# Counting source degrees in the first two blocks, issuing setup transfers from two engines, and dealing the dense work 48, 52, 48, 48

### What is the reference?

```python
edge_index = jnp.stack([src, dst])
h = jnp.maximum(_layernorm(x, axis=-1), 0.0)
x = x + _L0_gnn_ref(h, src, dst, ...)      # the dense half of this layer is what SHARES deals out
...
def _L3_gnn_ref(features, W, b, edge_index):
    h = features @ W.T + b
    src, dst = (edge_index[0], edge_index[1])
    msgs = jnp.take(h, dst, axis=0)
    agg = jax.ops.segment_sum(msgs, src, num_segments=n)
    deg = jax.ops.segment_sum(jnp.ones((src.shape[0],), h.dtype), src, num_segments=n)
    return jnp.where(deg[:, None] > 0, agg / deg[:, None], jnp.zeros_like(agg))
```

### What does the change do?

Two groups of dense work change stage (49, 51 becomes 48, 52 for `positions` and `lookup`). The 17 weight matrices stay with ScalarE's queue and the 20 small transfers (bias columns and rows) go behind the lists in SyncE's. The copy of the edge attributes, 10 pieces, is issued by SyncE and ScalarE in turn. The histogram gets a class of its own: the source halves are made in block 1 with groups 0 to 3, groups 4 and 5 are in block 2, groups 6 to 10 in block 3, and 11 to 49 in `positions`. The branch for unsorted keys works in 8 pieces instead of 5; the keys given are sorted and it isn't entered.

```diff
-SHARES = (49, 51, 48, 48)
+SHARES = (48, 52, 48, 48)
...
-    def load(self, act):
+    def load_matrices(self, act):
         for k, (_, ap, part) in enumerate(self.mats):
             act.dma_start(self.raw[:, k, :], ap[part * D:(part + 1) * D, :]).then_inc(self.s_in, 16)
+    def load_columns(self, sp):
         for k, (_, ap, part) in enumerate(self.cols):
-            act.dma_start(m.COL[:, k:k + 1], ...).then_inc(self.s_in, 16)
+            sp.dma_start(m.COL[:, k:k + 1], ...).then_inc(self.s_in, 16)
...
+class SourceCounts:
+    def halves(self, dve):
+        nc, src = self.nc, self.lists.any_src
+        dve.wait_ge(self.lists.s_src, 16)
+        nc.vector.tensor_scalar(self.i32[0][:], src[:], 8, None, ALU.logical_shift_right).then_inc(self.s_any, 1)
+        nc.vector.tensor_scalar(self.i32[1][:], src[:], self.low - 1, None, ALU.bitwise_and).then_inc(self.s_any, 1)
+        dve.wait_ge(self.s_any, 2)
+        nc.vector.tensor_copy(self.hi[:], self.i32[0][:]).then_inc(self.s_any, 1)
+        nc.vector.tensor_copy(self.lo[:], self.i32[1][:]).then_inc(self.s_any, 1)
+        dve.wait_ge(self.s_io, 2)
+        nc.vector.tensor_copy(self.io_lo16[:], self.io_lo[:]).then_inc(self.s_16, 1)
+        nc.vector.tensor_copy(self.io_hi16[:], self.io_hi[:]).then_inc(self.s_16, 1)
...
+    def one_hots_step(self, dve):
+        def body(i, u, has):
+            f = Flow(dve, has)
+            p = u % 2
+            f.after(self.s_hm, i - 2)
+            for c in range(TILE):
+                t = bass.ds(i * TILE + c, 1)
+                nc.vector.tensor_scalar(self.oh_lo[p][:, c, :], self.io_lo16[0:EP, :], self.lo[:, t], None, ALU.is_equal)
+                last = nc.vector.tensor_scalar(self.oh_hi[p][:, c, :], self.io_hi16[0:EP, :], self.hi[:, t], None, ALU.is_equal)
+            last.then_inc(self.s_oh, 1)
...
 def order_edges(nc, m, a, weights, lists, counts):
     # block 1
                 lists.load(sp, a)
+                weights.load_columns(sp)
             def _(act):
-                weights.load(act)
+                weights.load_matrices(act)
             def _(pool):
                 weights.constants(pool)
+                counts.numbers(pool)
             def _(dve):
                 dve.wait_ge(s_v, 4)
+                counts.halves(dve)
+                counts.one_hots(dve, 0, 1, 2, 3)
             def _(pe):
+                counts.products(pe, 0, 1, 2, 3)
     # block 2
             def _(sp):
-                for k in range(COPIES):
+                for k in range(0, COPIES, 2):
                     r = slice(k * E // COPIES, (k + 1) * E // COPIES)
                     sp.dma_start(m.edge["ea"][r, :], a["edge_attr_128"][r, :]).then_inc(m.s_ea, 16)
+            def _(act):
+                for k in range(1, COPIES, 2):
+                    r = slice(k * E // COPIES, (k + 1) * E // COPIES)
+                    act.dma_start(m.edge["ea"][r, :], a["edge_attr_128"][r, :]).then_inc(m.s_ea, 16)
+            def _(pe):
+                counts.products(pe, 4, 5)
             def _(dve):
+                counts.one_hots(dve, 4, 5)
...
 def edges_setup(nc, m, a, weights, lists, counts):
-    EARLY = 8
+    EARLY = 11
...
-            early(0, 1)
+            counts.one_hots(dve, 6)
-            early(2, 3, 4)
+            counts.one_hots(dve, 7, 8)
-            early(5, 6, 7)
+            counts.one_hots(dve, 9, 10)
...
-        beside(nc, m, a, P, 0, gpsimd=store_positions, ...
+        beside(nc, m, a, P, 0, back=EARLY, gpsimd=store_positions, ...
```

More of the change, by code:

```diff
@@ L171, in __init__ @@
         self.s_b3 = m.sem("w_b3_parts")
-    def load(self, act):
-        a, m = self.a, self.m
+    def load_matrices(self, act):
         for k, (_, ap, part) in enumerate(self.mats):
             act.dma_start(self.raw[:, k, :], ap[part * D:(part + 1) * D, :]).then_inc(self.s_in, 16)
+    def load_columns(self, sp):
+        a, m = self.a, self.m
         for k, (_, ap, part) in enumerate(self.cols):
[L178 to L182, removed]
+            sp.dma_start(m.COL[:, k:k + 1], ap[part * D:(part + 1) * D].rearrange("(p a) -> p a", a=1)).then_inc(self.s_in, 16)
+        sp.dma_start(self.rest[0][:], a["L2_gnn_edge_embed"]).then_inc(self.s_in, 16)
+        sp.dma_start(self.bmsg[:], a["L2_gnn_b_msg"].rearrange("(a n) -> a n", a=1).to_broadcast([TYPES, D])).then_inc(self.s_in, 16)
+        sp.dma_start(m.boutrow[:], a["L3_gnn_b"].rearrange("(a n) -> a n", a=1).to_broadcast([128, D])).then_inc(self.s_in, 16)
+        sp.dma_start(m.b3row[:], a["L0_gnn_b_self3"].rearrange("(a n) -> a n", a=1).to_broadcast([128, D])).then_inc(self.s_in, 16)
     def landed(self, eng):
@@ L556, in beside @@
 def beside(nc, m, a, P, chunk, sync=None, vector=None, gpsimd=None, tensor=None, sync_once=None, sync_end=None, vector_end=None,
-           gpsimd_end=None):
+           gpsimd_end=None, back=7):
     groups = -(-m.N // ROWS)
@@ L565, in sweeps @@
         together(eng, ([other(eng)] if other and first_other else []) + ([own(eng)] if own else []) + ([other(eng)] if other and not first_other else []),
-                 back=7, ahead=4)
+                 back=back, ahead=4)
     with nc.Block() as block:
@@ L634, in landed, with __init__, sb, numbers @@
         eng.wait_ge(self.s_kl, 16 * 2 * times)
-def order_edges(nc, m, a, weights, lists):
+class SourceCounts:
+    def __init__(self, nc, m, lists):
+        self.nc, self.m, self.lists, T = nc, m, lists, lists.T
+        self.n, self.low, self.high = T // TILE, 256, -(-m.N // 512) * 2
+        def sb(name, shape, dt=F32):
+            return lists.stack.enter_context(nc.sbuf_tensor("sc_" + name, shape, dt))
+        self.i32 = [sb(k, [EP, T], I32) for k in ("hi_i", "lo_i")]
+        self.hi, self.lo = sb("hi", [EP, T]), sb("lo", [EP, T])
+        self.io_lo, self.io_hi = sb("io_lo", [128, self.low]), sb("io_hi", [128, self.high])
+        self.io_lo16, self.io_hi16 = sb("io_lo16", [128, self.low], F16), sb("io_hi16", [128, self.high], F16)
+        self.oh_lo = [sb(f"oh_lo{k}", [EP, TILE, self.low], F16) for k in range(2)]
+        self.oh_hi = [sb(f"oh_hi{k}", [EP, TILE, self.high], F16) for k in range(2)]
+        self.s_io, self.s_any, self.s_16, self.s_oh, self.s_hm = (m.sem("sc_" + k) for k in ("iota", "any", "iota16", "onehot", "sums"))
+    def numbers(self, pool):
+        nc = self.nc
+        nc.gpsimd.iota(self.io_lo[:], [[1, self.low]], base=0, channel_multiplier=0, allow_small_or_imprecise_dtypes=True).then_inc(self.s_io, 1)
+        nc.gpsimd.iota(self.io_hi[:], [[1, self.high]], base=0, channel_multiplier=0, allow_small_or_imprecise_dtypes=True).then_inc(self.s_io, 1)
+    def halves(self, dve):
[9 more added lines that the diff above has]
+        nc.vector.tensor_copy(self.io_hi16[:], self.io_hi[:]).then_inc(self.s_16, 1)
+        dve.wait_ge(self.s_any, 4)
+        dve.wait_ge(self.s_16, 2)
+    def one_hots_step(self, dve):
+        nc = self.nc
+        def body(i, u, has):
[7 more added lines that the diff above has]
+            last.then_inc(self.s_oh, 1)
+        return body
+    def products_step(self, pe):
+        nc, m = self.nc, self.m
+        def body(i, u, has):
+            f = Flow(pe, has)
+            p = u % 2
+            f.after(self.s_oh, i)
+            for c in range(TILE):
+                first = isinstance(i, int) and i == 0 and c == 0
+                end = isinstance(i, int) and i == self.n - 1 and c == TILE - 1
+                for h in range(2):
+                    last = nc.tensor.matmul(m.bank[6 + h][:, 0:self.high], self.oh_lo[p][:, c, h * 128:(h + 1) * 128], self.oh_hi[p][:, c, :],
+                                            start=first, stop=end, skip_group_check=True)
+            last.then_inc(self.s_hm, 1)
+        return body
+    def one_hots(self, dve, *groups):
+        for i in groups:
+            self.one_hots_step(dve)(i, i % 4, lambda g: 0 <= g < self.n)
+    def products(self, pe, *groups):
+        for i in groups:
+            self.products_step(pe)(i, i % 4, lambda g: 0 <= g < self.n)
@@ L641, in order_edges @@
+def order_edges(nc, m, a, weights, lists, counts):
     E = m.E
@@ L644, in order_edges @@
     SPAN = E // EP
-    PIECE = E // 5
+    PIECES = 8
+    PIECE = E // PIECES
     COPIES = 10
@@ L699, in order_edges @@
         earlier = P.sb("earlier", [EP, EP])
-        part, rank, rank_i = P.sb("rank_parts", [EP, 6]), P.sb("rank", [EP, T]), P.sb("rank_i", [EP, T], I32)
+        part, rank, rank_i = P.sb("rank_parts", [EP, PIECES + 1]), P.sb("rank", [EP, T]), P.sb("rank_i", [EP, T], I32)
         idx = P.sb("idx", [EP, TILE], I32)
@@ L716, in _ @@
                         sp.dma_start(cols[k][:], a[k].rearrange("(p t) -> p t", p=EP)).then_inc(s_l, 16)
-                    for c in range(5):
+                    for c in range(PIECES):
                         if c:
@@ L729, in _ @@
                     lists.landed(sp, times=2)
+            @block.scalar
+            def _(act):
+                for k in range(1, COPIES, 2):
```

(51 more changed lines are left out.)

### What does the profiler show before the change?

How to read it: one execution, slowest core, us unless ns; L and a number is a source line. 1 busy time by engine, 2 the same in 40 slices (tenths; PEclk the granted TensorE clock), 3 DMA queues, 4 the chain that set the end, 5 groups by cost and what they waited for, 6 DMA issues and landing times. The chain is left out here.

```text
span 5498.5 us, 104416 instructions
## 1 busy us (share of the span) xinstructions
PE 4375.0 (80%) x24682; PEld 3278.1 (60%) x24851; DVE 3639.5 (66%) x13945; ACT 2803.1 (51%) x6163; POOL 3551.2 (65%) x3627
## 2 busy tenths in 40 slices
PE   6989877779999986347677478999999897776874
PEld 4657655548766876347655345666666794433874
DVE  7979866768657877443487378999999104444652
ACT  3768766668736855332111105888888222222431
POOL 5737676767505610757677705888887776776687
PEclk8999999999999999559899799999999558998897
DMA  6446577778798878456777498888987335443664
GB/s 195 162 155 201 192 235 234 258 240 283 248 303 275 291 261 291 145 157 219 244 163 146 72 290 253 284 283 284 285 286 261 104 115 165 142 145 106 140 118 63
DMA packets 713030, 1140.12 MB, mean 207 GB/s; under 512 B 103188, under 2 KB 373891, under 8 KB 712514
## 3 DMA queue, kind: packets, MB, share of 16 engines
q1 hardware_dynamic: 536698, 909.55, 50.9%
q0 software_dynamic: 134400, 161.92, 14.5%
q10 hardware_dynamic: 41736, 66.50, 3.3%
HBM read 626.38 MB, written 532.96 MB: 211 GB/s over the span
## 5 line engine op out<-in xcount | busy, mean ns | idle before, releaser
L1203 POOL DMA_INDIRECT G_V<-layer_rows,i_tb x400 | 378.2, 945 | 375.9 <-POOLq L277 227.9
L1227 PE MATMUL bank<-first_last_indicators,G_V 125*128 (+1 forms) x1600 | 273.3, 293 | 179.9 <-DVE G_V L1975 179.9
L2755 POOL TENSOR_TENSOR P_gA<-P_x,bn_scale 128x512 f32<-128x512 f32 x196 | 250.2, 1276 | 228.7 <-DMA P_x<-node_table 202.8
L1227 PEld LDWEIGHTS bank<-first_last_indicators,G_V 125*128 125x128 f32 x1600 | 277.6, 261 | 184.1 <-issue 129.7
L1203 POOL DMA_INDIRECT G_x<-node_table,i_src x200 | 191.4, 957 | 301.4 <-POOLq L277 240.7
L2148 POOL DMA_INDIRECT out<-O_out,i_srcf x200 | 317.5, 1588 | 105.6 <-issue 55.3
L2148 POOL DMA_INDIRECT node_table<-H_out,H_rows_of_src x200 | 321.5, 1608 | 94.4 <-issue 55.6
L2836 ACT ACTIVATE P_xh<-P_xh,P_nb,P_rs 128x128 f32<-128x128 f32 x784 | 320.2, 479 | 0.0
L1680 PE MATMUL bank<-B_S,B_V 127*128 127x125 f32 x2000 | 281.7, 286 | 47.0 <-DVE B_S L1656 34.9
L1680 PEld LDWEIGHTS bank<-B_S,B_V 127*128 127x128 f32 x2000 | 257.3, 201 | 58.1 <-issue 51.7
L2761 POOL TENSOR_TENSOR P_d<-P_hT,P_n 128x512 f32<-128x512 f32 x196 | 248.9, 1270 | 58.1 <-ACT P_n L2831 54.0
(11 more groups left out here) (480 smaller groups left out, 13911.3 us busy)
## 6 DMA issues: line engine op xcount, KB each, us to landing
P_x<-node_table SPq DMA_DIRECT2D x196, 512.0 KB
x_and_h<-P_xh SPq DMA_DIRECT2D x195, 512.0 KB
B_V<-values SPq DMA_DIRECT2D x250, 256.0 KB, 3.2
BN_g<-node_table SPq DMA_DIRECT2D x195, 256.0 KB
out<-P_out SPq DMA_DIRECT2D x195, 256.0 KB
node_table<-G_xg SPq DMA_DIRECT2D x95, 512.0 KB
values<-G_V SPq DMA_DIRECT2D x150, 256.0 KB
node_table<-lookup_xg SPq DMA_DIRECT2D x51, 512.0 KB
```

Source lines behind the costliest of these rows:

```text
L1203: pool.indirect_dma_start(out=rows[u][:, c, :], out_offset=None, in_=table, in_offset=index_of(index, i, c)).then_inc(landed[u], 16)
L1227: last = nc.tensor.matmul(m.bank[7][:, bass.ds((i * TILE + c) * 2, 2)], V[0:EP, c, :], m.ind[0:EP, bass.ds(i * TILE + c, 1), :].rearrange( ...
L2755: nc.gpsimd.tensor_tensor(t[v % 2][:], x[v][:, :, D:2 * D], m.Arow[:].unsqueeze(1).to_broadcast([128, TILE, D]), ALU.mult)\
```

### What were the times without the change?

| what | value |
|---|---|
| median of three runs | 5507.85 us |
| the profiled execution | 5500.24 us, its span 5498.5 us |
| TensorE, VectorE, ScalarE, GpSimd busy | 80%, 66%, 51%, 65% of the span |
| block 1: ScalarE's last weight transfer is issued | 18.55 us |
| block 2: SyncE issues the copy of the edge attributes | 19.79 to 26.98 us |
| block 3: first VectorE instruction | 28.16 us |
| `positions`: first VectorE instruction, last store issued | 68.61 us, 390.12 us |
| `lookup`: first VectorE instruction, last ScalarE work | 401.98 us, 667.83 us |
| granted TensorE clock, mean | 0.896 of full speed |

### What was expected?

VectorE was taken to bound `positions`, the background copy the end of block 3, and GpSimd's gathers to pace `lookup`. The terms -5 - 10 + 4 gave -11 us, or 5497 us, range 5488 to 5506 us.

### Faster or slower?

Change in run time: -0.18%.

The changed kernel took 5499.13 us (median of 20 runs, 5492.33 to 5504.34), the kernel before, now with as many runs, 5506.94 us (5500.83 to 5517.1). The ratio is 0.9982, with a 95% interval of 0.9976 to 0.9988: 9.9 us less (0.0018 of 5506.94), between 6.6 and 13.2. What it does show is where each stage begins.

What follows compares the result with a forecast made beforehand.

Steps and rivals of the forecast that it cites:

- The total: Whole kernel: -5 - 10 + 4 = -11 us, giving 5497 us, just at 0.2%.
- First blocks: Blocks 1 to 3: block 3 ends with the copy and its followers near 63 us, 5 us gained.
- The mechanism: Block 3: VectorE would end near 60 us, but the copy drains near 61.5 us with small stores queued behind it.
- A step inside it: Block 1: histogram matmuls at 0.33 us each last until 20 us; block end and copy start come 1 to 2 us later.
- `positions`: -10 us forecast: `positions`, bound by VectorE: fewer one-hots (5 us) and one full iteration (6 us), less 1 us: 10 us gained.
- The term for the histogram groups: `positions`: three iterations lose their one-hots, 1.68 us each, 5 us gained.
- The dense group: `positions`: one full iteration goes, 6 us gained, less 1 us for one-hots now beside the drain.
- `lookup`: +4 us forecast: Tail of `lookup`: one more dense group at 3.5 us, perhaps 4, so 4 us lost.
- Everything behind `lookup` should only move: Stages behind `lookup`: they should only shift in time, with no gain or loss in the sum.
- The way to the other side that I named: Later stage: TensorE at half clock for another stretch costs over 11 us, ending near 5520 us; slower by over 0.2%: 0.06.

Runs made afterwards that it cites:

- the late copy: Changed kernel with the edge-attribute copy taken out of block 2, issued by SyncE in 50 pieces, one per iteration of `positions`: 5492.73 us, ratio 0.9972.

### Why was the prediction right, and where its steps missed?

**The main cause.** The kernel is faster because histogram groups leave `positions`, a stage whose every microsecond of VectorE counts, and go into the first two blocks, in which VectorE had stood idle for 22.57 us. With the histogram moved alone, one issuing engine and the old shares, the kernel took 5494.96 us against 5504.52 us beside it (ratio 0.9986, 0.9977 to 0.9994), and the stage behind `lookup` started 11.8 us earlier: `positions` started 3.5 us earlier and lasted 8.1 us less. With the dense shares changed alone the ratio was 0.9996 (0.9987 to 1.0005): no gain.

**The total.** I forecast -11 us, 5497 us. It came to 5499.13 us, a ratio of 0.9982, or -9.9 us. That the sum was right to 1 us is luck: `positions` gained 3.9 us more than forecast, `lookup` lost 1.6 us more, and some 4 us were lost behind `lookup`, where I had put nothing.

**First blocks: -5 us forecast, -5.15 us in the trace.** The mechanism held: VectorE was through at 59.0 us (I said near 60), and then waited 4.45 us for the background copy at the barrier ahead of `positions`. With the copy moved out of these blocks that wait was 0.58 us and `positions` started at 59.51 instead of 63.46 us. A step inside it failed: I had block 1 end and the copy start 1 to 2 us later than before, because 32 histogram matmuls at 0.33 us each would take until 20 us. They ended at 17.91 us. The first 17 came 0.33 us apart, the last 14 only 0.17 us, the pace that they have in `positions` at the full granted clock of 1.00 (the profile gives 1.00 for all of block 1, for the slow ones too). The row that I read had shown both paces together: 16 matmuls in 4.54 us are 0.28 us each. The copy started 1.6 us earlier instead, at 18.19 us. Block 2 was about as long as before, as I had said (7.8 us from the first issue to the start of block 3, before 8.3 us), but by luck: I had given the second issuing engine no worth of its own and the two histogram groups in this block no cost. The issuing was over at 23.38 us, and TensorE's 16 matmuls, most of them at a granted clock of 0.50, ended last, at 25.19 us. With one issuer put back block 1 ended later, block 2 lasted 9.1 us, and `positions` started 2.6 us later, at 66.07 us.

**`positions`: -10 us forecast, -13.9 us in the trace.** The term for the histogram groups was mis-sized. I priced a one-hot group at VectorE's own 1.68 us, but an iteration shrinks by 2.03 us without it (4.40 us instead of 6.43 us), so three are worth 6.1 us where I had 5. In these two traces the first twelve steps from iteration to iteration even add up to 7.2 us less (51.0 instead of 58.2 us), as the first two with one-hots had taken 6.64 and 6.86 us before. The dense group came nearly as forecast: the last steps add up to 6.2 us less (38.1 instead of 44.3 us), and 0.7 us come back behind them, where I had 6 less 1. The other 1.2 us are in the start of the stage and in the loop. With the shares alone changed the stage lost 8.1 us where I had 5, and with the histogram alone it lost 8.1 us too. That the two add up to more than 13.9 us says that such parts carry an error of a microsecond or two each: the third step from iteration to iteration alone lasted between 3.8 and 5.2 us in different traces, while TensorE's granted clock rose from 0.50 to 1.00.

**`lookup`: +4 us forecast, +5.6 us in the trace.** I read 3.5 us from an iteration in which the dense work had already begun to drain, and allowed 4. The added group is a full iteration of 4.54 us. In this pair of traces the last steps add up to only 4.0 us more (41.9 instead of 38.0 us), as one of them had lasted 6.52 us before; in two other pairs with and without the added group it is 4.7 and 4.9 us. The rest is mainly 1.2 us in the third step, again while the granted clock was rising. With the shares alone it was +6.1 us, in the second trace of the changed kernel +8.5 us.

**"Everything behind `lookup` should only move": this step failed.** The front gave 13.5 us, the timed runs only 9.9, and 5.5 when the changed kernel was run again (ratio 0.9990, 0.9981 to 0.9999). The dense GRU stage, whose code the change does not touch, lasted 4 us longer in all four traces of kernels with both the moved histogram and the new shares (900.0 to 900.8 us) than in the four without that pair (896.3 to 896.7 us). The 13.5 us of the front less these 4 us come near the 9.9 us measured. With the shares put back to 49, 51, 48, 48 the changed kernel took 5492.36 us, ratio 0.9973 (0.9963 to 0.9983). Up to the end of `lookup` the share move gave 2.6 to 3.7 us with two issuers and cost 3.4 us with one. Both are no more than the 4 us of a slower `positions` loop, which in the first case the kernel with the old shares had and in the second the one with the new shares; without it the move is worth about nothing there, as with the shares alone (0.9 us). With the GRU stage the share move was probably a small loss in all; the intervals of 0.9982 and 0.9973 overlap, so this last is likely and not shown.

**The way to the other side that I named**, a longer stretch at half TensorE clock in a later stage, did not occur: the mean granted clock was 0.893 after and 0.896 before.

### What carries over to other kernels?

Price work that leaves a bound stage by the difference of two iterations, one with it and one without, both taken from the same part of the loop, and not by the engine's own busy time: here 2.03 us against 1.68. Before shortening an engine in a block that a barrier ends, look up what else must land there; a background copy started early is free only until the computation becomes shorter than it. And where a change is worth 0.2%, try its parts without each other: here one part brought the gain and the other may have cost some.

### What did the runs show of the hardware, unexpectedly?

Loops whose instructions are the same ran at two paces, by program. The dense GRU stage took 896.3 to 896.7 us in the traces of four kernels (the one before, with the shares alone, with the histogram alone, and changed with the old shares) and 900.0 to 900.8 us in four traces of three others (the changed one, twice, with one issuer, and with the late copy). In these the same step of every eight is 0.12 us longer: VectorE stands idle for 0.26 us instead of 0.14 us before one instruction and waits for nothing that the profile shows. 21 turns of the loop make 2.5 us of the 4; the rest is mainly four steps near the ends of the stage, 0.14 to 0.35 us longer each. In `positions`, the four iterations of a loop turn lasted 6.35, 6.45, 6.39 and 6.54 us in six traces and about 6.51, 6.59, 6.48 and 6.63 us in two (changed with old shares, changed with one issuer), which took away 4 us of what those two had gained. In the slow `positions` loop GpSimd's scatters were longer too, 1001 and 1000 ns on average against 981 to 984 ns. The programs differ in how many instructions stand ahead of the loops (the unrolled ends change with the shares and with the first iteration that has one-hots), but no run moved the code alone, so whether its place is the cause stays open.

The part behind `lookup` also varied by more than this stage: 4826.8 to 4829.2 us in four traces, 4835.2 to 4844.2 us in the other four, of which the GRU stage explains 4. Nothing here shows what the rest is. The two traces of the very same changed kernel differ there by 4.6 us. That is why one trace of each kernel, with 4 us between the totals in the wrong direction, could not have told the result.
